# The routed down product in rounded pieces: weights, hidden rows and bias split in two, one gather per block

## The chip, the cores and the metric

The kernel runs on one core of one Trainium2 chip. What is measured is the device time of one execution in microseconds, the median of the runs of a kernel. A profiled execution has a span (first to last instruction) and a time of its own, which lies about 2 us above it.

## What is computed

x has 8 batches of 100 tokens of 256 numbers. Four layers are added to it in turn, each behind a layer norm and a tanh gate: a cross attention (A), a block of causal attention with a small mixture of experts (B), a second cross attention (C), and a mixture of 8 experts with 684 hidden numbers, of which each token uses 2. The change is in the last one:

```python
d2 = |x|^2 + |centroid|^2 - 2 x @ centroid.T        # 8 distances per token
w, sel = top_k(sqrt(max(d2, 1e-12)), 2); w = softmax(w)
for e in range(8):
    h = silu(x @ Wg[e] + bg[e]) * (x @ W1[e] + b1[e])   # 256 -> 684
    out = out + we[:, e:e+1] * (h @ W2[e] + b2[e])      # 684 -> 256
```

## The kernel before

The program is written out engine by engine: each engine runs its list in order, and semaphores (wait_ge, then_inc) tie the lists. No scheduler moves anything. TensorE is PE, VectorE DVE, ScalarE ACT, GpSimd POOL in the profile; SP issues the plain loads.

The last mixture works on blocks. A router on VectorE (route) picks two experts per token; the 1600 pairs of token and expert are sorted into NBLK = 20 blocks of 128 rows, each block with one expert. GpSimd scatters the rows to a table in memory (token_slots), SP loads a block of 128 rows at a time to XB (four buffers), and GpSimd gathers the block's weights by an indirect DMA with the row numbers WROW: gather_weights(k) brings the gate and up weights (128 rows of 2736 numbers, 1.4 MB) to RAW[k % 3], gather_down(k) the down weights (128 rows of 1536, 0.8 MB) to DOWN[k % 2].

A float32 matmul shows as two records in the profile, one of float32r (rounded, tiles of type F32R) as one. Gate and up use sums of three rounded products instead of one in float32. ScalarE rounds the weights (gu_high: RAW to GUH), VectorE subtracts (gu_low: RAW minus GUH to GUL, two halves j = 0 and 1 of 128x1368 each); the same is done with the tokens (tokens_high, tokens_low: XTH, XTL). up1(k, j) then runs, for gate and for up, one matmul that adds the bias (PICKB picks the expert's row of BROWS) and six with 342 columns: 14 in all. gated1 (ScalarE, Silu) and gate_up1 (VectorE) make the hidden rows H1T, which turn_hidden transposes with three matmuls; hidden_high (ScalarE) copies them to HTT1 as plain float32. down1(k) is six float32 matmuls of HTT1 with DOWN (the profile shows two records for each); the bias b2 is a 115th row of the first, against a row of ones. rows_out(k) (VectorE) copies the row numbers (TROW) and scales the result by the router's weight to YO; add_rows(k) (GpSimd) adds YO to the output in memory by an indirect DMA, after the earlier one has landed (rows_added).

The engines' orders in the loop over k, which the prediction needs:

- TensorE: up1(k, 0), turn_hidden(k-1, 1), turn_tokens(k+1), up1(k, 1), down1(k-1), turn_hidden(k, 0).
- ScalarE: gated1(k, 0), tokens_high(k+1), hidden_high(k-1, 1), gu_high(k+1, 0), gated1(k, 1), gu_high(k+1, 1), hidden_high(k, 0).
- VectorE: gate_up1(k, 0), tokens_low(k+1), gu_low(k+1, 0), gate_up1(k, 1), gu_low(k+1, 1), rows_out(k-1).
- GpSimd: gather_weights(k+3), add_rows(k-1), gather_down(k+1); ahead of the loop gathers 1 and 2 and gather_down(1).

up1(k, j) waits for gu_low(k, j), and gu_high(k, j) for the landing of RAW[k % 3]. RAW[k % 3] is free for gather_weights(k+3) when gu_low(k, 1) is done.

Of the kernel before, what the change touches and what calls it, by code (L numbers as in the profile page):

```python
# [35 lines left out]
DN1 = 6 * D  # L36
# [14 lines left out]
def program(nc, t):  # L51

    with ExitStack() as ctx:
# [37 lines left out]
        UNIT = sb("UNIT", [40, 8], F32R)  # L91
        SM1 = sb("SM1", [S, 2, 4])
# [7 lines left out]
        def cut(region, at, n, parts=P):  # L100
# [93 lines left out]
        RAW = [cut(RB, 0, GU1), cut(RB, GU1, GU1), cut(RQ, 0, GU1)]  # L194
        GUH = [part("GUH0", [P, 4, 2, HH], "RW", 0), part("GUH1", [P, 4, 2, HH], "RW", GU1)]
        GUL = [part("GUL0", [P, 4, 2, HH], "RW", 2 * GU1), part("GUL1", [P, 4, 2, HH], "RW", 3 * GU1)]
        DOWN = [cut(RW, 4 * GU1, DN1).rearrange("p (t c) -> p t c", t=6),
                cut(RB, 2 * GU1, DN1).rearrange("p (t c) -> p t c", t=6)]
        ROWS = part("ROWS", [S, 2, B, D + 2], "RO", 0, F32)
        RESID = part("RESID", [S, B, D], "RQ", 0, F32)  # L200
        BRAW = cut(RO, 4224, 2 * HID1, 40)
        BROWS = part("BROWS", [P, 2 * HID1], "CTX", 0)
# [4 lines left out]
        HTT1 = part("HTT1", [P, 6, P], "WK", 0, F32)  # L207
# [3 lines left out]
        at_ = 2 * GU1 + DN1  # L211
# [52 lines left out]
            weights_loaded2 down_loaded0 down_loaded1 hidden_turned rows_out_ready  # L264
# [59 lines left out]
        def raw_gu(k, j):  # L324

            return RAW[k % 3].rearrange("p (w j c) -> p w j c", w=4, j=2)[:, :, j, :]

# [6 lines left out]
        def _(sp):  # L334
# [8 lines left out]
            load(EB[:, :], t["ebias"].partition_broadcast(S), "vectors_loaded")  # L343
            for dst, name in ((IDN, "ident"), (HS, "headsum"), (CS, "rope"), (CM, "causal"),
# [84 lines left out]
            load(DOWN[0], t["W2"][0:P].rearrange("p (t c) -> p t c", t=6), "moe1_small_loaded")  # L429
# [17 lines left out]
        def _(pe):  # L447
# [499 lines left out]
            pe.wait_ge(sem["moe1_small_loaded"], 80)  # L947
# [69 lines left out]
        def _(act):  # L1017
# [35 lines left out]
            act.wait_ge(sem["vectors_loaded"], 48)  # L1053
# [308 lines left out]
            def weights_there(k):  # L1362
                if k:
                    act.wait_ge(sem[f"weights_loaded{k % 3}"], 16 * ((k + 2) // 3))
                else:
                    act.wait_ge(sem["moe1_small_loaded"], 80)

            def gu_high(k, j):
# [3 lines left out]
                act.copy(GUH[k % 2][:, :, j, :], raw_gu(k, j)).then_inc(sem["expert_weights_high_ready"], 1)  # L1372

# [13 lines left out]
            def hidden_high(k, j):  # L1387
# [3 lines left out]
                act.copy(HTT1[0:HT1, 3 * j:3 * j + 3, :],  # L1391
# [4 lines left out]
            act.wait_ge(sem["moe1_small_loaded"], 80)  # L1396
# [29 lines left out]
        def _(pool):  # L1426
# [879 lines left out]
```

## Time and profile before

| | us |
|---|---|
| median of 3 runs | 867.09 (866.02 to 868.21) |
| the profiled execution | 866.02, its span 864.2 |

| engine | busy us | share of the span |
|---|---|---|
| TensorE | 740.8 | 86% |
| VectorE | 558.0 | 65% |
| ScalarE | 414.8 | 48% |
| GpSimd | 266.5 | 31% |

The block loop runs from about 692 us to the end. A share of the whole span says little about it, since the stages before have other limits; the views of the trace of this stretch alone are what counts. In every view the second number of a row is a duration, and the part in brackets says how long the engine had stood idle before it and who ended that.

### The profile page before, as it was taken

The page shows a single profiled execution, that of the slowest core. Times are in us where ns is not written, and L with a number is a line of the kernel's source. Part 1 is how long each engine was busy: PE and PEld are TensorE (multiplying, and loading weights), DVE is VectorE, ACT ScalarE, POOL GpSimd, SP SyncE. Part 2 cuts the span into 40 slices and gives each one's busy share as a digit, 9 for nine tenths or more (in the row PEclk, how much of TensorE's full clock was granted, in tenths as well). Part 3 has the DMA queues.
Part 4 walks back from the last instruction along what each step waited for, and adds up shares of the span by engine and source line. Part 5 has one row for each costly group of instructions (what it writes and reads, how often), then busy time and mean ns, then how long its engine had stood idle before and what let it go on. Part 6 is the DMA issues. An engine that isn't in the chain of part 4 may idle for free.

```text
span 864.2 us, 13607 instructions
## 1 busy us (share of the span) xinstructions
PE 740.8 (86%) x4770; PEld 618.3 (72%) x4770; DVE 558.0 (65%) x1030; ACT 414.8 (48%) x886; POOL 266.5 (31%) x232
## 2 busy tenths in 40 slices
PE   6999999998988399989997998888993089999995
PEld 3688888888954278469974676667662089999994
DVE  3469999998459799276665566776344046556651
ACT  4544444442352189354433565666561046655561
POOL 0174544441006244400025012223213514444442
PEclk9999999999999699879999999998885589999998
DMA  7700000000150000000005665530302559999983
GB/s 242 301 2 18 18 18 18 18 1 1 40 238 0 0 2 2 1 0 1 9 1 141 145 163 132 123 87 2 118 1 67 185 190 282 312 317 314 312 246 65
DMA packets 31249, 89.35 MB, mean 103 GB/s; under 512 B 4310, under 2 KB 22038, under 8 KB 27806
## 3 DMA queue, kind: packets, MB, share of 16 engines
q1 hardware_dynamic: 21805, 42.64, 16.5%
q0 software_dynamic: 9376, 45.84, 16.4%
q8 instruction: 40, 0.66, 0.3%
q14 instruction: 28, 0.22, 0.1%
HBM read 77.25 MB, written 13.85 MB: 105 GB/s over the span
## 4 chain that ended last, share of the span: by engine, by line
PE 54%; DVE 13%; issue 5%; DMA 4%; ACT 4%; POOL 2%; POOLq 0%; SPq 0%; DVEq 0%; ACTq 0%
PE PS L449 50%; POOL token_slots L1544 2%; DMA XB<-token_slots 2%; DVE RW L1721 2%; PE PS L987 1%; DVE SM L2019 1%; DVE WK L1781 1%; PE PS L621 1%; DVE WK L1778 1%; DVE RO L1724 1%; DMA KST<-mask_rows 1%; PE PS L838 1%; PE PS L933 1%; DVE M L2028 1%; PE PS L958 1%
## 5 line engine op out<-in xcount | busy, mean ns | idle before, releaser
L1439 POOL TENSOR_TENSOR PRODL<-RW,PRODH 128x361 fp32r<-128x361 f32 x64 | 64.8, 1015 | 113.1 <-ACT PRODH L1097 109.4
L449 PE MATMUL PS<-CTXH,WKV0H 128*128 128x362 f32 x256 | 86.3, 337 | 9.5 <-DVE RW L1677 8.9
L2019 DVE TENSOR_REDUCE SM<-PS 100x1 f32<-100x362 f32 x128 | 64.8, 531 | 43.9 <-PE PS L449 43.1
L449 PE MATMUL PS<-CTXL,WKV0H 128*128 128x362 f32 x256 | 84.6, 330 | 0.0
L449 PE MATMUL PS<-CTXH,WKV0L 128*128 128x362 f32 x256 | 84.2, 329 | 0.0
L1286 ACT ACTIVATE WK<-PS 120x400 f32<-120x400 f32 (+1 forms) x96 | 48.3, 507 | 43.2 <-PE PS L449 42.3
L449 PEld LDWEIGHTS PS<-CTXH,WKV0H 128*128 128x128 f32 x256 | 48.7, 190 | 15.9 <-DVE RW L1677 11.0
L449 PE MATMUL PS<-KST,QST 97*100 97x362 f32 x128 | 53.7, 431 | 6.4 <-DMA KST<-mask_rows 3.6
L1724 DVE TENSOR_REDUCE RO<-RW 128x100 f32<-128x400 f32 x64 | 56.1, 877 | 2.2
L1097 ACT CAST PRODH<-RW 128x361 fp32r<-128x361 f32 x64 | 31.8, 496 | 53.7 <-DVE RW L1677 53.5
L1561 POOL DMA_INDIRECT out<-YO,TROW x20 | 32.0, 1598 | 79.1 <-DVE YO L2146 75.0
L2067 DVE TENSOR_TENSOR GUL<-RB,GUH 128x1368 fp32r<-128x1368 f32 x28 | 44.2, 1580 | 15.2 <-issue 10.7
L1089 ACT COPY RW<-PS 128x361 f32<-128x361 f32 x64 | 29.5, 462 | 49.3 <-PE PS L449 47.8
L449 PE MATMUL PS<-GUH,XTH 128*128 128x342 f32 x160 | 51.7, 323 | 0.0
L449 PE MATMUL PS<-GUL,XTH 128*128 128x342 f32 x160 | 51.7, 323 | 0.0
L449 PE MATMUL PS<-GUH,XTL 128*128 128x342 f32 x160 | 51.5, 322 | 0.0
L449 PEld LDWEIGHTS PS<-CTXL,WKV0H 128*128 128x128 f32 x256 | 49.0, 191 | 0.0
L449 PEld LDWEIGHTS PS<-CTXH,WKV0L 128*128 128x128 f32 x256 | 48.7, 190 | 0.0
L1519 POOL TENSOR_TENSOR OT<-STD 128x400 f32<-128x400 f32 x8 | 8.3, 1036 | 118.0 <-ACT STD L1301 118.0
L1677 DVE TENSOR_TENSOR RW<-PS,RQ 128x400 f32<-128x400 f32 x64 | 36.2, 567 | 8.4 <-PE PS L449 7.5
L2137 DVE TENSOR_TENSOR STD<-PS,SIL 128x342 f32<-128x342 f32 x40 | 20.4, 511 | 31.1 <-PE PS L449 31.1
L958 PE MATMUL PS<-IDN,XB 128*128 128x128 f32 x40 | 8.0, 283 | 36.7 <-DMA XB<-token_slots 36.7
(302 smaller groups left out, 2068.1 us busy)
## 6 DMA issues: line engine op xcount, KB each, us to landing
KST<-keys_by_head SPq DMA_DIRECT2D x24, 362.0 KB
keys_by_head<-KTHL SPq DMA_DIRECT2D x8, 724.0 KB, 3.4
CTX<-ctxT SPq DMA_DIRECT2D x16, 361.0 KB, 6.6
token_slots<-slots SPq DMA_DIRECT2D x1, 2580.0 KB, 19.5
XB<-token_slots SPq DMA_DIRECT2D x20, 129.0 KB
RW<-WGU SPq DMA_DIRECT2D x1, 2304.0 KB, 8.6
RW<-WKV SPq DMA_DIRECT2D x1, 2048.0 KB, 9.9
RB<-W SPq DMA_DIRECT2D x1, 1368.0 KB
```

Source lines behind the costliest of these rows:

```text
L449: return pe.matmul(out, lhsT, rhs, start=start, stop=stop)
L1089: act.copy(VSB[:, i % 3, 0:KV], PS[:, 4 + i % 2, 0:KV]).then_inc(sem["a_values_copied"], 1)
L1097: act.copy(PRODH[:, i % 4, 0:KV], PROD[:, i % 3, 0:KV]).then_inc(sem["a_products_high_ready"], 1)
L1286: act.activation(PTC[0:CHT[c], q % 2, c, :], PS[0:CHT[c], 2 + c, 0:4 * S], ACT.Exp).then_inc(sem["c_exp_taken"], 1)
L1439: pool.tensor_tensor(low, raw, high, ALU.subtract).then_inc(sem["a_products_low_ready"], 1)
L1544: pool.indirect_dma_start(XSC, bass.IndirectOffsetOnAxis(ap=SLOT[:, c, b:b + 1], axis=0), ROWS[:, c, b, :], None).then_inc(sem["rows_scatt ...
L1561: pool.indirect_dma_start(t["out"], bass.IndirectOffsetOnAxis(ap=TROW[:, k:k + 1], axis=0), YO[:, k % 2, :], None, compute_op=ALU.add).the ...
L1677: dve.tensor_tensor(out, k, q, ALU.mult).then_inc(sem["a_products_ready"], 1)
L1724: dve.tensor_reduce(OT0[:, ti, tok(b)], PV[:, i % 2, :].rearrange("p (c i) -> p i c", c=NC), AX_X, ALU.add).then_inc(sem["a_heads_mixed"], 1)
L2019: dve.tensor_reduce(SM1[:, q % 2, j:j + 1], PS[0:S, i % 2, 0:KVE], AX_X, ALU.max, negate=True).then_inc(sem["c_maximum_found"], 1)
L2067: dve.tensor_tensor(GUL[k % 2][:, :, j, :], raw_gu(k, j), GUH[k % 2][:, :, j, :], ALU.subtract).then_inc(sem["expert_weights_low_ready"], 1)
L2137: dve.tensor_tensor(H1T[:, j, :], PS[:, 2 * j + 1, 0:HH], SIL1[:, j, :], ALU.mult).then_inc(sem["hidden_ready"], 1)
```

## The change

The down product gets the form that gate and up have. W2 is appended to the rows of W1 (ROW1 = 4272 numbers, 2.2 MB per block), so that one gather brings all and gather_down is gone. Three new operations per block make the parts: down_high(k) on ScalarE (RAW's last 1536 columns to DNH), down_low(k) on GpSimd (RAW minus DNH to DNL), and two hidden_low1(k, j) on VectorE (the transposed rows in PSUM minus HTH1, to HTL1); hidden_high now rounds. down1(k) is one matmul for the bias and 18 of 256 columns: 19 in one accumulation. The bias b2 is loaded at the start (B2E), rounded and split behind the other biases in BROWS. RAW[k % 3] is now free only after down_low(k) too.

```diff
-DN1 = 6 * D
+ROW1 = GU1 + 6 * D
...
             load(EB[:, :], t["ebias"].partition_broadcast(S), "vectors_loaded")
+            load(B2E[:, :], t["b2"], "vectors_loaded")
...
             def down1(k):
-                pe.wait_ge(sem["hidden_high_ready"], N0 + 2 * k + 2)
+                pe.wait_ge(sem["hidden_low_ready"], N0 + 2 * k + 2)
+                pe.wait_ge(sem["down_low_ready"], k + 1)
                 if k:
-                    pe.wait_ge(sem[f"down_loaded{k % 2}"], 16 * ((k + 1) // 2))
                     pe.wait_ge(sem["rows_out_ready"], 2 * k)
+                out = PS[:, 7, 0:D]
+                mm(out, PICKB[:, k:k + 1].to_broadcast([P, P]), BROWS[:, 2 * HID1:2 * HID1 + D], True, False)
                 for x in range(6):
-                    rows = HT1 if x else HT1 + 1
-                    m = mm(PS[:, 7, 0:D], HTT1[0:rows, x, :], DOWN[k % 2][0:rows, x, :], x == 0, x == 5)
+                    hi, lo = DNH[k % 2][0:HT1, x, :], DNL[k % 2][0:HT1, x, :]
+                    mm(out, HTH1[0:HT1, x, :], hi, False, False)
+                    mm(out, HTL1[0:HT1, x, :], hi, False, False)
+                    m = mm(out, HTH1[0:HT1, x, :], lo, False, x == 5)
                 m.then_inc(sem["down_summed"], 1)
...
+            def down_high(k):
+                weights_there(k)
+                if k >= 2:
+                    act.wait_ge(sem["down_summed"], N0 + k - 1)
+                act.copy(DNH[k % 2][:, :, :], raw_down(k)).then_inc(sem["down_high_ready"], 1)
...
-            act.wait_ge(sem["zeros_set"], 8)
+            act.copy(BROWS[0:40, 2 * HID1:2 * HID1 + D], B2E[:, :]).then_inc(sem["bias_rows_ready"], 1)
...
             for k in range(NBLK + 1):
                 if k < NBLK:
+                    down_high(k)
                     gated1(k, 0)
...
-            def gather_down(k):
...
+            def down_low(k):
+                pool.wait_ge(sem["down_high_ready"], k + 1)
+                if k == 0:
+                    pool.wait_ge(sem["bias_rows_ready"], 4)
+                pool.tensor_tensor(DNL[k % 2][:, :, :], raw_down(k), DNH[k % 2][:, :, :],
+                                   ALU.subtract).then_inc(sem["down_low_ready"], 1)
...
-            gather_down(1)
             for k in range(NBLK + 1):
+                if k < NBLK:
+                    down_low(k)
                 if k + 3 < NBLK:
+                    pool.wait_ge(sem["down_low_ready"], k + 1)
                     pool.wait_ge(sem["expert_weights_low_ready"], N0 + 2 * k + 2)
                     gather_weights(k + 3)
                 if k:
                     add_rows(k - 1)
-                    if k + 1 < NBLK:
-                        gather_down(k + 1)
...
+            def hidden_low1(k, j):
+                dve.wait_ge(sem["hidden_high_ready"], N0 + 2 * k + j + 1)
+                dve.tensor_tensor(HTL1[0:HT1, 3 * j:3 * j + 3, :],
+                                  PS[0:HT1, 5 + j, 0:3 * P].rearrange("p (x c) -> p x c", x=3),
+                                  HTH1[0:HT1, 3 * j:3 * j + 3, :],
+                                  ALU.subtract).then_inc(sem["hidden_low_ready"], 1)
...
                     tokens_low(k + 1)
+                if k:
+                    hidden_low1(k - 1, 1)
                 if k + 1 < NBLK:
                     gu_low(k + 1, 0)
...
                 if k:
                     rows_out(k - 1)
+                if k < NBLK:
+                    hidden_low1(k, 0)
```

The order on GpSimd in the middle of the loop, two blocks, before. `out` is add_rows, 2736 columns are the gate and up weights, 1536 the down weights.

```order
L1561 DMA out<-YO,TROW 3360x256
L1553 DMA RB<-W,WROW 128x1536
L1548 DMA RB<-W,WROW 128x2736
L1561 DMA out<-YO,TROW 3360x256
L1553 DMA RW<-W,WROW 128x1536
L1548 DMA RQ<-W,WROW 128x2736
```

And in the changed kernel:

```order
L1577 DMA out<-YO,TROW 3360x256
L1570 TENSOR_TENSOR DNL_91<-RB,DNH_89 128x1536
L1562 DMA RB<-W,WROW 128x4272
L1577 DMA out<-YO,TROW 3360x256
L1570 TENSOR_TENSOR DNL_90<-RQ,DNH_88 128x1536
L1562 DMA RQ<-W,WROW 128x4272
```

The subtraction stands where the gather of the down weights stood, and the one gather that is left stands behind it.

VectorE, one block, before: STD is gate_up1's output H1T, SIL its input from ScalarE.

```order
L2137 TENSOR_TENSOR STD<-PS,SIL_96 128x342
L2129 TENSOR_TENSOR XTL<-PS,XTH 128x256
L2067 TENSOR_TENSOR GUL_87<-RQ,GUH_85 128x4x342
L2137 TENSOR_TENSOR STD<-PS,SIL_96 128x342
L2067 TENSOR_TENSOR GUL_87<-RQ,GUH_85 128x4x342
L2142 CAST TROW<-XB 128x1
L2146 TENSOR_SCALAR YO<-PS,XB 128x256
```

And in the changed kernel:

```order
L2153 TENSOR_TENSOR STD<-PS,SIL_101 128x342
L2145 TENSOR_TENSOR XTL<-PS,XTH 128x256
L2158 TENSOR_TENSOR HTL_100<-PS,HTH_99 114x384
L2083 TENSOR_TENSOR GUL_87<-RQ,GUH_85 128x4x342
L2153 TENSOR_TENSOR STD<-PS,SIL_101 128x342
L2083 TENSOR_TENSOR GUL_87<-RQ,GUH_85 128x4x342
L2165 CAST TROW<-XB 128x1
L2169 TENSOR_SCALAR YO<-PS,XB 128x256
L2158 TENSOR_TENSOR HTL_100<-PS,HTH_99 114x384
```

Two hidden_low1 (HTL) came in, one ahead of the first gu_low (GUL), one at the end; nothing else moved.

## Rows read from the trace of the kernel before

**Rows 1.** Chain that ended last, block loop: start, us, engine, tile, line, records

```profile
749.41 2.19 PE PS L449 x14
...
752.15 4.78 PE PS L449 x26
...
757.26 2.19 PE PS L449 x14
...
843.61 2.19 PE PS L449 x14
```

**Rows 2.** Waits from 700 to 850 us: who waited for whom, us, times, longest

```profile
PE PS L449 <- DVE GUL L2067: 0.8, 1, 0.8
```

**Rows 3.** Windows: us, busy time per engine, granted clock, DMA share, GB/s

```profile
540.00:550.00 10.00, 8.29 (x90) 5.99 (x83) 6.83 (x18) 5.74 (x14) 0.00 (x0) 1.00 0.37 79
720.00:840.00 120.00, 120.00 (x738) 114.03 (x736) 74.33 (x107) 69.02 (x108) 53.53 (x46) 1.00 0.92 301
```

**Rows 4.** Timeline, one block: start, us, engine, operation, count, idle before and its releaser

```profile
760.67 1.35 ACT L1372 CAST GUH<-RB 128x1368 fp32r<-128x1368 f32 x1
...
762.06 1.58 DVE L2067 TENSOR_TENSOR GUL<-RB,GUH 128x1368 fp32r<-128x1368 f32 x1 [1.20 <-issue]
763.56 0.51 DVE L2137 TENSOR_TENSOR STD<-PS,SIL 128x342 f32<-128x342 f32 x1
763.99 1.57 DVE L2067 TENSOR_TENSOR GUL<-RB,GUH 128x1368 fp32r<-128x1368 f32 x1
...
765.54 0.47 DVE L2146 TENSOR_SCALAR YO<-PS,XB 128x256 f32<-128x256 f32 x1
...
766.29 1.60 POOL L1561 DMA_INDIRECT out<-YO,TROW  x1 [3.71 <-DVE YO L2146]
768.20 0.97 POOL L1553 DMA_INDIRECT RB<-W,WROW  x1 [0.30 <-issue]
```

**Rows 5.** Tile QST (ns min/median/max), and a pair of its matmuls in the timeline

```profile
L449 PE MATMUL PS<-QST,KST x192: 252/267/524, 486.7 to 617.8; 101*120 101x200 f32 x128, 101*122 101x200 f32 x64
...
560.26 0.36 PE L449 MATMUL PS<-QST,KST 101*120 101x200 f32 x2
```

**Rows 6.** Three source lines on GpSimd: ns min/median/max, first and last start

```profile
L1439 POOL TENSOR_TENSOR PRODL<-RW,PRODH x64: 948/974/1232, 40.9 to 192.8; 128x361 fp32r<-128x361 f32 x64
...
L1431 POOL TENSOR_TENSOR OTL<-RO,OTH x7: 1904/1916/1937, 87.5 to 205.7; 128x800 fp32r<-128x800 f32 x7
...
L1446 POOL TENSOR_TENSOR WOUT0L<-RW,WOUT0H x2: 2399/2400/2401, 62.8 to 85.1; 128x1024 fp32r<-128x1024 f32 x2
```

**Rows 7.** Timeline in layer B, VectorE and GpSimd, two meetings

```profile
266.14 0.57 DVE L1783 TENSOR_TENSOR RQ<-RQ,WK 128x400 f32<-128x400 f32 x1
...
268.08 1.29 DVE L1783 TENSOR_TENSOR RQ<-RQ,WK 128x400 f32<-128x400 f32 x1
...
266.15 1.47 POOL L1461 TENSOR_TENSOR RQ<-WK,CS 128x400 f32<-128x400 f32 x1 [1.60 <-ACT WK L1151]
267.89 1.05 POOL L1461 TENSOR_TENSOR RQ<-WK,CS 128x400 f32<-128x400 f32 x1 [0.27 <-ACT WK L1151]
```

**Rows 8.** Timeline in layer C, GpSimd and VectorE

```profile
516.87 3.00 POOL L1507 TENSOR_TENSOR QST<-QALL,COLS 96x800 fp32r<-96x800 f32 x2
...
519.11 0.78 DVE L2028 CAST M<-SM 100x4 fp32r<-100x4 f32 x1
```

**Rows 9.** Timeline in layer A, VectorE, beside the first L1446 of rows 6

```profile
62.96 0.57 DVE L1721 TENSOR_TENSOR RW<-PS,RW 128x400 f32<-128x400 f32 x1 [0.93 <-issue]
```

**Rows 10.** Chain that ended last, ahead of the loop

```profile
683.08 8.17 DMA XB<-token_slots
...
691.26 6.91 DMA XB<-token_slots
```

**Rows 11.** Timeline of the first 16 us, SP and TensorE

```profile
3.69 0.41 SPq L336 DMA_DIRECT2D EB<-ebias  x1
...
15.27 0.94 PE L449 MATMUL PS<-XC,RW 128*128 128x400 f32 x2 [2.12 <-DMA RW<-WQ]
```

More of the change, by code:

```diff
@@ L91, in program @@
         UNIT = sb("UNIT", [40, 8], F32R)
+        B2E = sb("B2E", [40, D])
         SM1 = sb("SM1", [S, 2, 4])
@@ L192, in program @@
         CSQ = CENTS[0:S, 48:56]
-        RAW = [cut(RB, 0, GU1), cut(RB, GU1, GU1), cut(RQ, 0, GU1)]
+        RAW = [cut(RB, 0, ROW1), cut(RB, ROW1, ROW1), cut(RQ, 0, ROW1)]
         GUH = [part("GUH0", [P, 4, 2, HH], "RW", 0), part("GUH1", [P, 4, 2, HH], "RW", GU1)]
         GUL = [part("GUL0", [P, 4, 2, HH], "RW", 2 * GU1), part("GUL1", [P, 4, 2, HH], "RW", 3 * GU1)]
-        DOWN = [cut(RW, 4 * GU1, DN1).rearrange("p (t c) -> p t c", t=6),
-                cut(RB, 2 * GU1, DN1).rearrange("p (t c) -> p t c", t=6)]
+        DNH = [part("DNH0", [P, 6, D], "RW", 4 * GU1), part("DNH1", [P, 6, D], "RQ", ROW1)]
+        DNL = [part("DNL0", [P, 6, D], "RO", ROW1), part("DNL1", [P, 6, D], "RB", 2 * ROW1)]
         ROWS = part("ROWS", [S, 2, B, D + 2], "RO", 0, F32)
         RESID = part("RESID", [S, B, D], "RQ", 0, F32)
-        BRAW = cut(RO, 4224, 2 * HID1, 40)
-        BROWS = part("BROWS", [P, 2 * HID1], "CTX", 0)
+        BRAW = cut(RO, ROW1, 2 * HID1, 40)
+        BROWS = part("BROWS", [P, 2 * HID1 + D], "CTX", 0)
         XB = part("XB", [P, 4, D + 2], "Y", 0, F32)
@@ L206, in program @@
         XTL = part("XTL", [P, 2, KD, P], "SQ", 2 * KD * P)
-        HTT1 = part("HTT1", [P, 6, P], "WK", 0, F32)
+        HTH1 = part("HTH1", [P, 6, P], "WK", 0)
+        HTL1 = part("HTL1", [P, 6, P], "WK", 6 * P)
         SIL1 = part("SIL1", [P, 2, HH], "WK", 12 * P, F32)
         H1T = STD[:, :, 0:HH]
-        at_ = 2 * GU1 + DN1
+        at_ = 2 * ROW1 + 6 * D
         ROUTE = cut(RB, at_, 256)
@@ L324, in raw_gu, with raw_down @@
         def raw_gu(k, j):
-            return RAW[k % 3].rearrange("p (w j c) -> p w j c", w=4, j=2)[:, :, j, :]
+            return RAW[k % 3][:, 0:GU1].rearrange("p (w j c) -> p w j c", w=4, j=2)[:, :, j, :]
+        def raw_down(k):
+            return RAW[k % 3][:, GU1:ROW1].rearrange("p (t c) -> p t c", t=6)
         QUADS = 4 * B
@@ L428, in _ @@
             load(RAW[0], t["W1"][0:P], "moe1_small_loaded")
-            load(DOWN[0], t["W2"][0:P].rearrange("p (t c) -> p t c", t=6), "moe1_small_loaded")
             load(ROUTE, t["route"], "moe1_small_loaded")
@@ L946, in _ @@
             pe.wait_ge(sem["router_result_ready"], 3)
-            pe.wait_ge(sem["moe1_small_loaded"], 80)
+            pe.wait_ge(sem["moe1_small_loaded"], 64)
             mm(PS[0:S, 7, 0:B * 8], EARLIER, chosen, True, False)
@@ L967, in up1 @@
                     pe.wait_ge(sem["moe_turned_copied"], 10)
-                    pe.wait_ge(sem["bias_rows_ready"], 2)
+                    pe.wait_ge(sem["bias_rows_ready"], 4)
                     pe.wait_ge(sem["router_result_ready"], 7)
@@ L984, in turn_hidden @@
                 if k:
-                    pe.wait_ge(sem["hidden_high_ready"], N0 + 2 * k + j - 1)
+                    pe.wait_ge(sem["hidden_low_ready"], N0 + 2 * k + j - 1)
                 for x in range(3):
@@ L1052, in _ @@
             act.preload_act_table_set("natural_log_exp_and_others")
-            act.wait_ge(sem["vectors_loaded"], 48)
+            act.wait_ge(sem["vectors_loaded"], 64)
             norm(0)
@@ L1365, in weights_there @@
                 else:
-                    act.wait_ge(sem["moe1_small_loaded"], 80)
+                    act.wait_ge(sem["moe1_small_loaded"], 64)
             def gu_high(k, j):
@@ L1630, in _ @@
             dve.wait_ge(sem["gates_ready"], 1)
-            dve.wait_ge(sem["vectors_loaded"], 48)
+            dve.wait_ge(sem["vectors_loaded"], 64)
             for i in range(4):
@@ L2147, in rows_out @@
                                   ALU.mult).then_inc(sem["rows_out_ready"], 1)
-            dve.wait_ge(sem["bias_rows_ready"], 1)
-            dve.tensor_tensor(BROWS[32:40, :], BRAW[32:40], BROWS[32:40, :],
-                              ALU.subtract).then_inc(sem["bias_rows_ready"], 1)
+            for at in (0, 2 * HID1):
+                dve.wait_ge(sem["bias_rows_ready"], 2)
+                raw = BRAW[32:40] if at == 0 else B2E[32:40, :]
+                n = 2 * HID1 if at == 0 else D
+                dve.tensor_tensor(BROWS[32:40, at:at + n], raw, BROWS[32:40, at:at + n],
+                                  ALU.subtract).then_inc(sem["bias_rows_ready"], 1)
             gu_low(0, 0)
@@ L2239 @@
     arrays["ebias"] = a["L0_ffn_expert_bias"]
+    b2 = np.zeros((40, D), f)
+    b2[0:8] = b2[32:40] = a["L1_ffn_b2"]
+    arrays["b2"] = b2
     arrays["WQ0"] = rows(a["L0_xattn_Wq"])
```

25 lines of the change are left out of this document (8 added, 17 removed).

## The prediction, made before the changed kernel ran

> **What bounds the kernel now.** I read the chain of work first, over the last stage. Over the block loop it is TensorE alone [rows 1]: per block 26 matmul records (the 14 of the second half of gate and up, then the 12 of the down product) in 4.78 us, three transposes, the 14 of the next first half in 2.19 us, three transposes and two of the tokens. The pattern returns every 7.86 us: 843.61 less 749.41 is 12 blocks of 7.85. The waits say the same: over 150 us TensorE waits 0.8 us for VectorE, once [rows 2]. The windows show TensorE busy throughout 120 us, VectorE 74.3 (62%), ScalarE 69.0, GpSimd 53.5, the DMA share 0.92 and the granted clock 1.00, that is 2.4 GHz [rows 3]. So a shorter down product pays at once, until something else closes a longer loop.
>
> The other engines' own order has to be read too. In one block VectorE runs gu_low, gate times up, gu_low, YO (a tiny row number ahead of it) from 762.06 to 766.01 (3.95 us) [rows 4]; GpSimd's add of rows starts 0.28 us after YO and takes 1.60 us, its next operation follows 0.3 us after that [rows 4].
>
> **The down product on TensorE.** Now 12 records take 4.78 - 2.19 = 2.59 us [rows 1], 0.216 each. After: 19 fp32r matmuls of 256 columns with one record each (one of them for the bias). No row has this form. From above: fp32r with 342 columns is issued every 2.19 / 14 = 0.156 us [rows 1]; from below: 101x200 took 0.36 us for two, of which one lasts 0.267, so 0.095 apart [rows 5]. A line through both gives 0.12 at 256 columns, 19 x 0.12 = 2.28 us. TensorE's block falls to 7.86 - 2.59 + 2.28 = 7.55 us, -0.31 (bounds 0.11 and 0.13: -0.50 and -0.12). Alone this is -6.2 us over 20 blocks.
>
> **ScalarE** gets one cast of 128x1536 per block. 1368 columns take 1.35 us [rows 4], so about 1.50. Its busy time per block is now 69.0 x 7.86 / 120 = 4.5 us [rows 3]; with the cast 6.0, under 7.55. It stands right behind hidden_high, when ScalarE has nothing else; queued behind it are gated1, tokens_high and hidden_high. Gate's sum is there 1.1 us into a block, the cast ends about 2.0 us in; this delays gated1 by about 1 us, but up1's second group ends at 2.19 us, so only gate times up is some 0.4 us late, and its reader is 5 us away. Nothing on the path.
>
> **VectorE** gets two hidden_low1 of 114x384. Gate times up, 342 columns with one input in PSUM, takes 0.51 [rows 4]; 0.55 each, 1.1 us per block; with the 4.9 of now (74.3 x 7.86 / 120) 6.0 us, under 7.55. The first stands after YO and is read 5 us later; the second is needed by down1 and follows hidden_high by 0.6 us, while TensorE has the 2.19 us of up1's second half before it. Hidden.
>
> **GpSimd** loses one gather (0.97 us) and gets down_low, 128x1536 minus 128x1536, both in SBUF. 361 columns take 0.97 (median), 800 take 1.92, 1024 take 2.40 [rows 6]. All three lie on one line, 2.15 ns per further column: 2.40 + 512 x 0.00215 = 3.50 us, which I take. Bounds: 4.1 above, the 0.97 of 361 columns scaled up; 3.3 below, where no row of this kind leads, for what a longer run may save. GpSimd's block is busy 3.5 us now (53.5 x 7.86 / 120); less 0.97, plus 3.50 and three gaps of up to 0.3, about 6.9. By busy time it fits too.
>
> **What closes a longer loop** is that down_low cannot run beside gu_low. In [rows 7] two pairs with both inputs in SBUF meet. DVE at 266.14 took 0.57, and POOL, starting 0.01 later, took 1.47, where it takes 1.05 otherwise. POOL at 267.89 took its 1.05, to 268.94; DVE at 268.08 took 1.29 instead of 0.57 and ended 0.43 after POOL. So whoever comes second stands still until 0.14 us before the first ends. The same shows in [rows 8] for a POOL operation of 1.5 us: the second of the two runs from 518.4 to 519.87, and the tiny cast at 519.11 lasts 0.78 us, until then. In [rows 9] a DVE operation with only one input in SBUF starts 0.14 us after the POOL operation of 2.40 us that begins at 62.8 [rows 6], and keeps its 0.57. gu_low (RB and GUH) and down_low (RB and DNH) are of the first kind; gate times up, YO and hidden_low1 (one input in PSUM) of the second. The Trainium skill (SBUF — State Buffer, "Who interferes with whom") has the rule that a VectorE instruction with two SBUF inputs contends with a GpSimd instruction that reads SBUF, as an exclusive lock for the whole instruction. By that rule the trace agrees.
>
> Can they miss each other? GpSimd is free for down_low only after add_rows, 0.28 + 1.60 + 0.15 = 2.03 us after YO. VectorE's next gu_low starts 3.91 us after YO now (766.01 to 762.06 + 7.86) [rows 4]. The 1.9 us between do not hold 3.5 us. down_low comes first, gu_low(k+1, 0) stands behind it, and with it, in order on VectorE, gate times up, gu_low(k+1, 1) and YO; YO lets add_rows go, and add_rows the next down_low. TensorE's up1(k+1, 0) waits for the delayed gu_low. One turn of that ring:
> down_low 3.50; from its end to YO's end 3.95 - 0.14 = 3.81; to add_rows 0.28; add_rows 1.60; to down_low 0.15 (0 to 0.3, [rows 4]). Sum 9.34 us (bounds 9.0 and 10.1). If gu_low came first by a little, down_low would stand behind it and the second gu_low behind down_low: same members, same sum. The ring is longer than TensorE's 7.55, so the matmul saving vanishes, and each period costs 9.34 - 7.86 = +1.48 us.
>
> The Trainium skill (GPSIMD Engine Reference, "3.1 Elementwise — side-by-side cycle accounting", 4497 ns for a tensor_tensor of 2048 columns) would give 3.37 us for 1536 by proportion, an estimate; the period would be 9.2 and the total 2 us less.
>
> How many periods? The first add_rows waits for YO(0), which comes at the start of block 2, so the periods of blocks 1 and 2 go at 7.55: 2 x -0.31 = -0.6. The 17 from there to block 19 are ring periods, the first about half: 16.5 x 1.48 = +24.4. Block 19 has no gu_low behind it; its down product is 0.3 shorter, hidden_low1 0.55 longer: 0.
>
> **Before the loop.** XB's first two loads take 8.17 and 6.91 us beside the gathers and start the loop [rows 10]. Rows of weights become 17 KB for 11 and 6, same bytes, and gather 3 moves behind down_low(0): the first load meets longer packets (up to +3), the second an emptier queue (down to -4). TensorE's first half block lies between. +0.5 (-1 to +3). The load of B2E is one more issue on SP, like EB's 0.41 us, ahead of WQ, for which TensorE waits 2.12 us [rows 11]: +0.4 (0 to 0.4). BROWS' two more small operations lie in ScalarE's and VectorE's wait for the router. Later gathers are issued about 5 us later in a block than now, with three buffers; the DMA share falls, as the same bytes move in 9.3 us.
>
> **Sum**: -0.6 + 24.4 + 0.5 + 0.4 = +24.7 us. The profiled execution took 866.02 (span 864.2), so 890.7 for one like it; it is the fastest of three, 1.1 under their median 867.09, to which I add: 891.8.
>
> **Rivals.** (1) Faster: the two engines do not block each other here, say because a tensor_tensor of 1536 columns lets the other in between. It decides once gu_low keeps its 1.58 us beside down_low. Then TensorE bounds at 7.55: -6.2 + 0.9 + 0.2 = -5.1, 862.0. For it: no pair in the trace is held up by a POOL operation longer than 1.5 us [rows 8]. Against: none of those lets the other in before its end, though its columns are half of these. Chance 0.07. (2) The ring turns partly: down_low yields in parts, so that it and gu_low together need a microsecond less, period 8.3: 16.5 x 0.45 + 0.3 = +8, 875. Chance 0.10. (3) The ring with a slower down_low (4.1 us, and the gap of 0.3) or with a falling clock, since TensorE idles 1.8 us per block: 16.5 x 0.8 = +13 more, 905. Against the clock: at 83% busy it was 1.00 [rows 3]. Chance 0.12. (4) No block, but the gathers or add_rows (queued behind 2.2 MB, awaited by the next add_rows) bound at 7.7 to 7.9: within 0.3% of now, 867. The DMA share of 0.92 speaks for it [rows 3]. Chance 0.03.
>
> **Numbers.** Forecast 0.68, with a range of its own of 886 to 898 (period 9.1 to 9.6). To hold 8 in 10 I take half of (3) and a part of (2): 877 to 905. A measurement here tells 0.3%, 2.6 us. Slower: 0.68 + 0.10 + 0.12 = 0.90; same 0.03; faster 0.07.
>
> **What would show it.** TensorE's pattern returns every 9.3 us, with 1.8 us idle ahead of up1(k+1, 0), released by gu_low; the first gu_low of a block takes about 4 us (2.7 standing, 1.43 working), the second 1.58; down_low takes 3.5; YO waits no longer for down1; the down product, by its records, 2.3 us. Wrong, if gu_low keeps 1.58 beside a running down_low (then 862), if down_low lasts 4 us or more (then 900 and over), or if TensorE's granted clock leaves 1.00 in the loop.

## The result, and the profile after

| | before | after |
|---|---|---|
| median, us | 867.65 (866.02 to 869.59, 4 runs) | 891.05 (890.23 to 892.51, 4 runs) |
| ratio | | 1.0271 (1.0244 to 1.0298) |
| the profiled execution | 866.02, span 864.2 | 894.35, span 892.5 |

The change makes the kernel 23.4 us slower. Over the loop the chain of work is no longer TensorE's, as in [rows 1]. Its longest piece is now VectorE's gu_low (start, us, engine, tile, line):

```profile
772.13 0.37 PE PS L455
772.50 1.49 DVE GUL L2083
...
774.05 0.39 DVE YO L2169
775.92 1.25 ACT GUH L1382
777.19 4.12 DVE GUL L2083
```

This is one block of the pattern; it returns 9.2 us later (781.36 less 772.13). The chain names ScalarE's rounding ahead of the long gu_low, because no semaphore ties gu_low to down_low: what gu_low stands for inside its 4.12 us has to be read from the timeline below. The waits from 700 to 870 us, beside the single 0.8 us of [rows 2], are (who waited for whom, us, times, longest):

```profile
POOL out L1577 <- DVE YO L2169: 33.2, 17, 4.1
PEld PS L455 <- DVE GUL L2083: 27.2, 17, 1.9
PE PS L455 <- DVE GUL L2083: 23.1, 17, 1.7
```

TensorE waits once a block, 17 times, 1.4 us each. The window that answers to [rows 3] (TensorE, its weight loads, VectorE, ScalarE, GpSimd; clock, DMA share, GB/s):

```profile
720.00:840.00 120.00, 101.54 (x720) 98.10 (x719) 107.87 (x118) 76.60 (x105) 92.80 (x40) 1.00 0.79 265
```

TensorE is busy 101.5 us of 120. VectorE's records add up to 107.9, but some 33 of these (13 blocks by 2.5) are a gu_low that stands still. The timeline of one block shows it; in [rows 4] the two gu_low took 1.58 and 1.57:

```profile
766.56 4.06 POOL L1570 TENSOR_TENSOR DNL<-RB,DNH 128x1536 fp32r<-128x1536 f32 x1
...
766.75 0.56 DVE L2158 TENSOR_TENSOR HTL<-PS,HTH 114x384 fp32r<-114x384 f32 x1
...
767.98 4.09 DVE L2083 TENSOR_TENSOR GUL<-RQ,GUH 128x1368 fp32r<-128x1368 f32 x1 [0.68 <-ACT GUH L1382]
...
770.89 2.03 POOL L1562 DMA_INDIRECT RB<-W,WROW  x1 [0.27 <-POOL DNL L1570]
...
771.13 1.48 ACT L1388 CAST DNH<-RQ 128x1536 fp32r<-128x1536 f32 x1
...
772.42 1.57 DVE L2083 TENSOR_TENSOR GUL<-RQ,GUH 128x1368 fp32r<-128x1368 f32 x1
...
773.97 0.47 DVE L2169 TENSOR_SCALAR YO<-PS,XB 128x256 f32<-128x256 f32 x1
...
774.72 1.58 POOL L1577 DMA_INDIRECT out<-YO,TROW  x1 [1.80 <-DVE YO L2169]
...
775.77 4.08 POOL L1570 TENSOR_TENSOR DNL<-RQ,DNH 128x1536 fp32r<-128x1536 f32 x1
```

gu_low starts at 767.98 under a running down_low, which ends at 770.62. gu_low ends at 772.07, that is 1.45 later, so it stood for 2.5 us. The second gu_low, with no partner on GpSimd, takes 1.57. YO follows it at once, add_rows comes 0.28 after YO, and the next down_low right behind add_rows: the ring of the prediction.

**Where the time of the profiled execution lies.** The lines are XB's first load, the start of up1(1, 0) and the start of up1(19, 0):

```profile
689.78 10.09 DMA XB<-token_slots
...
709.64 2.46 PE PS L455 x14
...
873.68 2.46 PE PS L455 x14
```

The spans differ by 28.3 us. XB's first load is issued 6.7 us later than before (689.78 against 683.08, [rows 10]); the program ahead of it differs by one small load and two small operations on the bias, and from 620 to 630 us the granted clock was 0.56 in this execution and 1.00 in the one before. The other four executions of the changed kernel take 890.2 to 892.5 us, so I count this part to the execution, not to the change. It may be a cost of the change in part: in the twelve experiments below that load is issued between 683.90 and 687.78, never as early as in the trace of the kernel before. From the load's issue to up1(1, 0): 19.86 against 18.91, +0.95. From up1(1, 0) to up1(19, 0): 164.04 against 141.62, +22.4. From there to the end: 18.8 against 20.6, -1.8. Without the first part that is 21.6 of the 23.4 us between the medians. The other 1.8 us are not placed; the time ahead of the load may hold them.

### The profile page after: what moved, and what is told of

Read it like the earlier page. It is cut to its first block, busy times and chain, and to the rows that moved or that the text cites. A ratio compares the mean times of both kernels' runs of the same rounds, so it can differ in the third digit from the quotient of the medians.

```text
span 892.5 us, 13984 instructions
## 1 busy us (share of the span) xinstructions
PE 747.7 (84%) x4910; PEld 625.3 (70%) x4910; DVE 618.7 (69%) x1071; ACT 442.4 (50%) x907; POOL 335.9 (38%) x232
## 4 chain that ended last, share of the span: by engine, by line
PE 41%; DVE 25%; issue 7%; ACT 7%; DMA 3%; POOLq 0%; SPq 0%; DVEq 0%; ACTq 0%
PE PS L455 38%; DVE GUL L2083 11%; ACT GUH L1382 3%; DVE RW L1737 1%; DVE WK L1797 1%; DVE SM L2035 1%; DMA XB<-token_slots 1%; PE PS L627 1%; DVE WK L1794 1%; DMA KST<-mask_rows 1%; ACT HTH L1407 1%; DVE RO L1740 1%; DVE HTL L2158 1%; DVE STD L2153 1%; DVE YO L2169 1%
## 5 line engine op out<-in xcount | busy, mean ns | idle before, releaser
L2083 DVE TENSOR_TENSOR GUL<-RB,GUH 128x1368 fp32r<-128x1368 f32 x28 | 74.1, 2648 | 9.0 <-ACT GUH L1382 9.0
L1570 POOL TENSOR_TENSOR DNL<-RB,DNH 128x1536 fp32r<-128x1536 f32 x14 | 55.8, 3989 | 16.2 <-ACT DNH L1388 16.2
L455 PE MATMUL PS<-BROWS,PICKB 128*128 128x342 f32 (+1 forms) x100 | 35.5, 355 | 26.8 <-DVE GUL L2083 24.5
```

Of the source, the lines that this page charges most:

```text
L455: return pe.matmul(out, lhsT, rhs, start=start, stop=stop)
L1570: pool.tensor_tensor(DNL[k % 2][:, :, :], raw_down(k), DNH[k % 2][:, :, :], ALU.subtract).then_inc(sem["down_low_ready"], 1)
L2083: dve.tensor_tensor(GUL[k % 2][:, :, j, :], raw_gu(k, j), GUH[k % 2][:, :, j, :], ALU.subtract).then_inc(sem["expert_weights_low_ready"], 1)
```

## Experiments

All start from the changed kernel. The period is the time of one block in us, taken from the third to the seventeenth YO, over 14 blocks: 7.85 before, 9.25 after.

| run | us | ratio to before (95%) | period |
|---|---|---|---|
| e1, down_low on VectorE, end of block | 885.59 | 1.0177 (1.0153 to 1.0202) | 8.73 |
| e2, memsets for down_low | 878.63 | 1.0118 (1.0098 to 1.0137) | 8.38 |
| e3, gu_low with one input | 882.42 | 1.0160 (1.0140 to 1.0179) | 8.65 |
| e4, down_low of 1024 columns | 876.43 | 1.0080 (1.0058 to 1.0102) | 8.37 |
| e5, on VectorE, head of block | 866.83 | 0.9980 (0.9970 to 0.9990) | 7.80 |
| e6, as e5, two gathers | 867.05 | 0.9985 (0.9970 to 1.0000) | 7.80 |
| e7, GpSimd, behind gu_low(k+1, 1) | 898.91 | 1.0343 (1.0325 to 1.0360) | 9.69 |
| e8, copies for down_low | 902.25 | 1.0371 (1.0342 to 1.0399) | 9.98 |
| e9, on VectorE, middle of block | 868.22 | 0.9995 (0.9981 to 1.0008) | 7.80 |
| e10, as e9, two gathers | 867.50 | 0.9987 (0.9974 to 1.0001) | 7.86 |
| e11, as e2, gather ahead | 860.54 | 0.9907 (0.9887 to 0.9928) | 7.51 |
| e12, the change with two gathers | 895.73 | 1.0321 (1.0293 to 1.0349) | 9.64 |

### Is it the exclusion? Memsets instead of the subtraction, two orders

```diff
-                pool.tensor_tensor(DNL[k % 2][:, :, :], raw_down(k), DNH[k % 2][:, :, :],
-                                   ALU.subtract).then_inc(sem["down_low_ready"], 1)
+                for i, n in enumerate((6, 6, 3)):
+                    if i:
+                        pool.wait_ge(sem["down_low_ready"], 3 * k + i)
+                    pool.memset(DNL[k % 2][:, 0:n, :].bitcast(F32), 0.0).then_inc(sem["down_low_ready"], 1)
```

> The changed kernel with down_low's subtraction replaced by three memsets of DNL on GpSimd (1536, 1536 and 768 columns), so the low part of the down weights is left out of the result. The rows of before give 1.24 us for 1368 columns and 2.66 for 3072, so 1.4 + 1.4 + 0.75 and two short gaps: GpSimd is held for about as long as by down_low, 3.6 us, but reads no SBUF. Theory (exclusion through the inputs in SBUF): every gu_low takes 1.58 us, the period falls to TensorE's 7.5 to 7.6, 861 to 865. Rival A (GpSimd's time is what counts: down_low's place in its queue makes add_rows and the gather late): the period stays at 9.2, about 890.

Measured 878.63. One of gu_low's groups in e2 (ns, min/median/max):

```profile
L2085 DVE TENSOR_TENSOR GUL<-RB,GUH x18: 1566/1578/1585, 722.9 to 825.1; 128x1368 fp32r<-128x1368 f32 x18
```

Not one gu_low stands, though 28 of the 38 run beside a memset, and memsets hold GpSimd as long as down_low did. So the standing needs a reading by GpSimd, as the theory has it. But the period fell to 8.38, not to 7.55: something else closed a loop. The chain of e2 names it:

```profile
806.21 8.59 DMA out<-YO,TROW
...
815.59 2.51 POOL out L1579
818.10 1.41 POOL DNL L1573
...
819.56 1.39 POOL DNL L1573
...
821.00 0.75 POOL DNL L1573
...
822.01 0.50 POOL RQ L1562
...
823.30 8.70 DMA out<-YO,TROW
```

add_rows goes out right behind a gather of 2.2 MB and lands 8.6 us later; the next add_rows waits for it, and the memsets and the next gather stand behind that. This is rival A's mechanism, GpSimd's own order, at a smaller size. So in e11 the gather was put ahead of the memsets:

```diff
                 if k < NBLK:
-                    down_low(k)
+                    pool.wait_ge(sem["down_high_ready"], k + 1)
                 if k + 3 < NBLK:
...
                     gather_weights(k + 3)
+                if k < NBLK:
+                    down_low(k)
```

> As e2_memset (878.6 us, period 8.34), with the gather of k+3 ahead of the three memsets instead of behind them (it waits for down_high(k) and gu_low(k, 1)); the low part of the down weights is left out as there. In e2 the chain went, over two blocks (806.21 to 823.30), add_rows to its landing 8.6, wait 0.8, next add_rows' issue 2.5, memsets 3.6, gather's issue, and again add_rows: 17.1 us, since add_rows goes out 1.5 us behind a gather of 2.2 MB and the next one waits for its landing. Theory (GpSimd's order, gather right ahead of add_rows, made the 8.34): the gather is out 3.8 us earlier, add_rows meets less of it in the queue, no engine stands for another, the period falls to TensorE's 7.55 and the time to 861 to 866: the gain of the matmuls alone. Rival (the volume of the DMAs bounds at about 8.3 once TensorE is faster): 875 to 879.

Measured 860.54, period 7.51. In e11 no gu_low stands (1.57 to 1.59), and the chain is TensorE's:

```profile
768.79 4.46 PE PS L455 x33
773.26 0.33 PE PS L993 x3
773.59 2.18 PE PS L455 x14
775.77 0.33 PE PS L993 x3
```

That is 8.4 us faster than before, which needs both: no exclusion and an early gather. Of the 30.5 us between the changed kernel and e11, 12.4 come with the memsets alone and 18.1 only with the gather ahead. The loop gives 6.2 of the 8.4: from the first YO to the last it is 138.42 us, 144.58 before. Another 1.6 lie behind the last add_rows (see Block 19 below). The same bytes moved in blocks of 7.51 us, so the volume of the DMAs, the rival, does not bound at 8.3. The low part is left out here, and the gather may go that early only because a memset, unlike down_low, does not read the buffer that the gather fills. So this is a bound, not a version.

### Does the ring hold down_low's whole length?

```diff
-                pool.tensor_tensor(DNL[k % 2][:, :, :], raw_down(k), DNH[k % 2][:, :, :],
+                pool.tensor_tensor(DNL[k % 2][:, 0:4, :], raw_down(k)[:, 0:4, :], DNH[k % 2][:, 0:4, :],
...
-                    m = mm(out, HTH1[0:HT1, x, :], lo, False, x == 5)
+                    m = mm(out, HTH1[0:HT1, x, :], lo if x < 4 else hi, False, x == 5)
```

> The changed kernel with down_low shortened to 4 of the 6 pieces, 128x1024 instead of 128x1536 (the products of the last two pieces use DNH in DNL's place, so their low part is wrong). Theory (the ring holds down_low's whole length): down_low takes 2.40 us, 1.10 less, the period 9.22 - 1.10 = 8.12, the time 891.05 - 16.5 x 1.10 = 872.9 (870 to 876). Rival D (each meeting of the two engines costs a fixed amount): under 3 us less, 888 to 891. Rival A (gathers bound): no change, 891.

Measured 876.43, just outside 870 to 876. From add_rows' start to down_low's end it is 4.04 us here (766.99 to 771.03) against 5.13 in the changed kernel (774.72 to 779.85): 1.09 less. The shortest periods are 8.11 to 8.14, as expected; others are 8.2 to 9.1, and three times in 120 us add_rows waited for the earlier one's landing. Rivals D and A are out. Of the 18.2 us of the expectation 14.6 came by the medians, 16.6 by the ratios. The rest is in the longer periods; that these are e2's second loop is likely from those waits, not shown for each.

### What must the two instructions read?

In e3 gu_low gets one input in SBUF, in e8 down_low becomes copies with one. The edit of e3:

```diff
-                dve.tensor_tensor(GUL[k % 2][:, :, j, :], raw_gu(k, j), GUH[k % 2][:, :, j, :],
-                                  ALU.subtract).then_inc(sem["expert_weights_low_ready"], 1)
+                dve.tensor_scalar(GUL[k % 2][:, :, j, :], raw_gu(k, j), 0.001, None,
+                                  ALU.mult).then_inc(sem["expert_weights_low_ready"], 1)
```

> The changed kernel with gu_low's subtraction on VectorE replaced by a multiplication of RAW with a number, so it has one input in SBUF instead of two; the low part of gate's and up's weights is wrong by that. down_low stays as it is. Theory (only two inputs in SBUF on VectorE's side stand behind GpSimd's subtraction): the first gu_low of a block is no longer held (at most 1.58 us, less if one input is read faster), the period is 7.5 to 7.6, 861 to 865. Rival C (any VectorE operation that reads SBUF is held by down_low): the first of each block lasts until down_low's end plus its own time, the period stays at 8.5 to 9.2, 880 to 890.

```profile
761.42 4.03 DVE L2083 TENSOR_SCALAR GUL<-RQ 128x1368 fp32r<-128x1368 f32 x1 [0.68 <-ACT GUH L1382]
...
765.79 0.85 DVE L2083 TENSOR_SCALAR GUL<-RQ 128x1368 fp32r<-128x1368 f32 x1
```

Measured 882.42, rival C's time; my theory fell here. With one input the instruction is faster, 0.85 us for 1368 columns, and stands under down_low all the same: down_low ends at 764.71, this gu_low at 765.45. The rows of before had it already: the tiny cast of [rows 8] has one input in SBUF and took 0.78 us beside GpSimd, where its line takes 0.17 by the median. The Trainium skill (SBUF — State Buffer, "Who interferes with whom") has it that a tensor_scalar can run in a two-port mode, which contends with GpSimd as well; by that, the trace agrees. What stays free beside down_low is what has an input in PSUM: hidden_low1 keeps its 0.54 to 0.56 in all runs, and in e7 some twenty of them lie wholly inside a down_low.

e8 has e2's edit with `pool.tensor_copy(DNL[k % 2][:, 0:n, :], DNH[k % 2][:, 0:n, :])` in the memset's place.

> As the run with three memsets (878.6 us), with three copies DNH to DNL in their place (1536, 1536, 768 columns), so the low part of the down weights is wrong: GpSimd reads one SBUF tensor, not two and not none. The kernel before copies 2048 columns in 1.89 us, so 1.4 + 1.4 + 0.75, 3.7 in all. Theory 1 (GpSimd must read two SBUF tensors for the exclusion): as with memsets, gu_low 1.58 us each, 875 to 880. Theory 2 (any reading of SBUF by GpSimd excludes VectorE's two-input operation): gu_low stands for a copy's rest, up to 1.4 us at a time, first gu_low of a block 3 to 5 us, the period about 9.3, 885 to 892.

Measured 902.25, theory 2, and 10 us past its range. One gu_low from VectorE's timeline, and two copies from the chain:

```profile
777.62 4.04 DVE L2085 TENSOR_TENSOR GUL<-RB,GUH 128x1368 fp32r<-128x1368 f32 x1
...
778.73 1.49 POOL DNL L1573
...
780.27 2.72 POOL DNL L1573
```

gu_low ends at 781.66, that is 1.44 after the first copy (780.22), and the second copy, which now stands under gu_low, takes 2.72 us instead of 1.49. e2's second loop comes on top: here add_rows lands 9.1 us after its issue. So on GpSimd's side one input in SBUF is enough, and none is free.

### The same arithmetic without a partner: down_low on VectorE

down_low(k) is a dve.tensor_tensor behind hidden_low1(k, 0), the end of VectorE's block; GpSimd keeps its DMAs.

> The changed kernel with one line moved: down_low(k) runs on VectorE, behind hidden_low1(k, 0), and GpSimd has only its DMAs left. Theory (VectorE and GpSimd exclude each other while both have two inputs in SBUF, and the ring down_low, gu_low, gate times up, gu_low, YO, add_rows closes at 9.22 us): no operation is left that could stand, a gu_low takes 1.58 us, down_low about 1.77 (gu_low's 1.58 by 1536/1368), VectorE's block 5.6 + 1.8 = 7.4 us, TensorE's 7.5; the period is 7.5 to 7.9 and the time 861 to 868. Rival A (the one gather of 17 KB rows and its late issue bound the loop): the period stays near 9.2, 888 to 891. Rival B (the cast on ScalarE or the 19 matmuls cost more than they show): the period stays above 8.5, 880 or more.

Measured 885.59, 18 us past the theory's range, though down_low took 1.75 us and every gu_low 1.58. The time is rival B's (880 or more), but e5 below keeps its cast and its 19 matmuls and has a period of 7.80, so not its reason. The chain of e1:

```profile
768.83 1.68 DVE DNL L2143
...
770.76 9.95 DMA RB<-W,WROW
...
780.74 1.34 ACT GUH L1382
...
786.52 1.68 DVE DNL L2143
```

That is 17.7 us for two blocks: the buffer is given back at the end of the block, the gather lands 10 us later, and the rounding waits for it. Rival A's mechanism, a late gather, appears as soon as the ring is gone. So in e5 down_low was moved to the head of the block:

```diff
                 if k < NBLK:
+                    down_low(k)
                     gate_up1(k, 0)
...
                     hidden_low1(k, 0)
-                    down_low(k)
```

> As the run with down_low on VectorE (885.6 us, period 8.45), but down_low(k) stands at the head of VectorE's block, ahead of gate_up1(k, 0), not at its end. In that run the chain went, over two blocks, gather 9.95, rounding and VectorE's block to down_low's end 7.7, gather again: 17.7 us for 2 blocks, 8.85 each. Theory (that second loop, the buffer RAW given back late, closed it): the gather goes out about 5 us earlier, the loop falls under 7.5, the period is 7.6 to 8.0 (TensorE 7.5, add_rows' traffic), the time 862 to 870. Rival (add_rows, which lands only 7 to 9 us after its issue because it stands behind 2.2 MB, closes it): the period stays at 8.3 or more, 878 and over.

Measured 866.83, period 7.80: the theory. This is the changed arithmetic whole, 24 us faster than the change and 1.7 us faster than before, a difference within the 0.3% that the prediction takes as what a measurement tells. TensorE is busy 119.72 of 120 us, but the down product takes longer than in e11. It waits for hidden_low1, which down_low has pushed back: hidden_low1 ends at 773.25, and down1's first matmul starts at 773.30. One block earlier in the chain:

```profile
763.29 2.19 PE PS L455 x14
765.48 0.03 issue
765.52 2.50 PE PS L455 x19
```

e6 takes the gather apart into two (gate and up ahead of add_rows, down behind it).

> As e5_vectore_early, with the weights of a block gathered by two DMAs as in the kernel before (2736 and 1536 numbers a row): the first goes out when gu_low(k, 1) is done, the second behind add_rows, when down_low(k) is done. Theory (the one gather of 17 KB rows makes add_rows and the next weights late): add_rows lands in about 4 us as before, never waits for the earlier one, and the period is TensorE's 7.5 to 7.7: 861 to 866, under the kernel before. Rival (the DMA's volume bounds, 2.45 MB at the 0.92 share of before in 7.86 us, 7.2 at a share of 1.0): 7.8 to 7.9, 866 to 870, no better than the run with one gather.

Measured 867.05 with the same 7.80. That is the rival's number, but not its reason: TensorE was the bound in e5 already, and e11 moved the same bytes in 7.51. e9 moves down_low behind hidden_low1(k-1, 1), e10 does it with two gathers.

> As e5_vectore_early (866.8 us, period 7.80), with down_low(k) on VectorE moved from the head of its block to behind hidden_low1(k-1, 1), ahead of gu_low(k+1, 0). In e5 TensorE's down product began 0.31 us after the last matmul of up1(k, 1) instead of 0.16, and then took 0.2 to its second matmul instead of 0.12, in the trace right behind the end of hidden_low1(k-1, 1), which down_low had pushed back by 1.76 us. Theory (that wait is the 0.25 us between 7.80 and the forecast 7.55): the down product follows without a gap, the period is 7.55, the time 866.8 - 20 x 0.25 = 861.8 (860 to 864). Rival (the later gather, out about 2 us later than in e5, takes it back): 7.8 or more, 867 and over.

Measured 868.22. The gap goes, as the theory says:

```profile
771.68 4.45 PE PS L455 x33
```

These 33 records took 4.72 in e5. Ten of 17 periods of e9 are 7.58 to 7.63. The others reach 9.08, and the mean is 7.80 again. The waits of e9 from 720 to 840 us tell why:

```profile
POOL out L1570 <- DMA out<-YO,TROW: 27.7, 9, 4.2
```

The gather, its issue now held by a gu_low (2.07 us instead of 0.97), is out about two microseconds later in the block, and add_rows stands behind 2.2 MB again: nine times it waits for the earlier one's landing. The rival was right.

> As e9_vectore_middle, with two gathers per block as in e6. Theory: where TensorE alone bounds, one gather or two makes no difference: 7.55, 860 to 864. Rival (in e9 the one gather is late): this one is faster than e9 by 2 us or more.

Measured 867.50, so neither the theory (860 to 864) nor the rival (2 us under e9): 0.7 us is within the scatter. add_rows still waits for a landing six times, and gu_high now waits for its gather 13 times, 12.6 us in all from 700 to 870 us. Splitting the gather exchanges one wait for another; why it comes out even was not tried.

### GpSimd kept, fewer meetings by order

In e7 down_low waits for the last gu_low of the block, and the gather is taken apart into two.

```diff
                 pool.wait_ge(sem["down_high_ready"], k + 1)
+                pool.wait_ge(sem["expert_weights_low_ready"], N0 + 2 * min(k + 1, NBLK - 1) + 2)
...
-                if k < NBLK:
-                    down_low(k)
                 if k + 3 < NBLK:
...
                     gather_weights(k + 3)
+                if k < NBLK:
+                    down_low(k)
+                if k + 3 < NBLK:
+                    pool.wait_ge(sem["down_low_ready"], k + 1)
+                    gather_down(k + 3)
                 if k:
                     add_rows(k - 1)
```

> down_low stays on GpSimd, whole and with both inputs in SBUF, but waits for gu_low(k+1, 1) and stands ahead of add_rows(k-1); two gathers as in e6. So it starts when VectorE has done the last two-input operation of its block, and has about 4.4 us (7.5 less gu_low, gate times up, gu_low) until the next. Theory (the price is the meeting and the ring through YO and add_rows, not GpSimd's 3.5 us): every gu_low takes 1.58 us, down_low 3.5, the period 7.6 to 8.2, the time 862 to 873. Rival (down_low also holds VectorE's YO and hidden_low1, or GpSimd's block with 3.5 + 3 issues is too long in this order): 8.5 and over, 880 and over.

Measured 898.91, the rival. GpSimd's list is full, without a gap over 0.31 us:

```profile
760.02 3.50 POOL L1578 TENSOR_TENSOR DNL<-RB,DNH 128x1536 fp32r<-128x1536 f32 x1
763.78 2.01 POOL L1569 DMA_INDIRECT RB<-W,WROW  x1 [0.27 <-POOL DNL L1578]
766.10 2.27 POOL L1585 DMA_INDIRECT out<-YO,TROW  x1 [0.30 <-issue]
768.67 0.98 POOL L1564 DMA_INDIRECT RB<-W,WROW  x1 [0.30 <-issue]
769.68 3.48 POOL L1578 TENSOR_TENSOR DNL<-RB,DNH 128x1536 fp32r<-128x1536 f32 x1
```

769.68 less 760.02 is 9.66. Two of the three issues are longer than elsewhere (2.01 instead of 0.95, 2.27 instead of 1.58): they start under a gu_low of VectorE (763.13 to 764.97, 765.31 to 766.88) and end 0.82 and 1.49 after it. Nor were the meetings avoided: 14 of the 38 gu_low still met a down_low and took up to 3.48 us. So e7 does not show what down_low on GpSimd costs with no meeting at all.

### Was it the merged gather?

e12 issues the one gather as two, one behind the other in its place, all else as changed.

> The changed kernel with its one gather per block taken apart into two (2736 and 1536 numbers a row, one behind the other where the one stood), down_low on GpSimd as it is. Theory (the ring down_low, gu_low, gate times up, gu_low, YO, add_rows sets the 9.22 us, and the gather is not in it): the two issues lie in the 3.8 us between down_low's end and YO; the period is 9.2 to 9.4 (add_rows can be up to 0.2 late behind them), 889 to 895. Rival (merging the gathers cost part of the 23 us): under 886.

Measured 895.73, period 9.64: as a whole merging saves 4 to 5 us, and the rival (under 886) is out. The theory's range (889 to 895) was missed, since both issues start under a gu_low and take 2.03 and 1.58 us instead of 0.95 and 0.97:

```profile
766.22 2.03 POOL L1564 DMA_INDIRECT RB<-W,WROW  x1 [0.27 <-POOL DNL L1577]
768.55 1.58 POOL L1569 DMA_INDIRECT RB<-W,WROW  x1 [0.30 <-issue]
770.44 1.61 POOL L1584 DMA_INDIRECT out<-YO,TROW  x1 [0.30 <-issue]
```

GpSimd no longer waits for YO ahead of add_rows, and its list is 9.64 long, down_low to down_low. The granted clock fell too: its mean from 720 to 840 us was 0.94, and at 777.10, after a wait, 14 matmuls took 3.34 us instead of 2.19. By the traces merging saves 6.3 us from the first YO to the last (173.36 against 167.10) and 1.6 behind the last add_rows, and costs 2.8 ahead of the loop, where XB's first load takes 10.09 us with one gather and 6.73 with two (from its issue to up1(1, 0) 19.86 against 17.09).

## The prediction, point by point

**Total.** 891.8 forecast, 891.05 measured. The mechanism was right, but that the number is so close is partly luck: of the +24.7 us forecast, the trace places 21.6 (the loop 1.4 less than forecast, the end 1.8 less), and the medians lie 23.4 apart.

**TensorE.** The down product: 2.28 us forecast; in the unimpeded chain of e11 4.46 - 2.19 = 2.27. TensorE's block: 7.55 forecast, 7.51 in e11. The matmuls alone were forecast at -6.2 us, and e11's loop is 6.2 shorter. Rival 1's 862.0 is close to e11's 860.5, but only with the gather moved. With this kernel's own order, removing the exclusion gives 878.6 (e2). So rival 1 was priced without the second loop, which I had put under (4), as 7.7 to 7.9 and by the volume; it is 8.4, by the order: add_rows behind the gather.

**ScalarE and VectorE's additions.** 1.50 and 0.55 forecast, 1.48 and 0.54 to 0.56 measured. None bounds the changed kernel: where the profile's chain runs through them, gu_low stands for down_low behind them anyway.

**Exclusion and ring.** The exclusion is shown by e2 (no reading on GpSimd, no standing), the ring by e4 (1.09 us off down_low, 1.1 off the shortest periods). Member by member: down_low's end to YO's end 3.81 forecast, 3.82 measured (770.62 to 774.44); to add_rows 0.28 and 0.28; add_rows with gap and down_low 1.60 + 0.15 + 3.50 = 5.25 forecast, 5.13 measured. Sum 9.34 forecast, 9.23 measured. The term that missed is the gap of 0.15: there is next to none. down_low itself is 3.46 to 3.50 where it starts free (twice, at 702.47 and 711.49), as forecast. One thing the prediction had too narrow: it took VectorE to stand only with both inputs in SBUF. One is enough (e3), which changed nothing here, as gu_low has two.

**A sign that misled.** "Wrong, if down_low lasts 4 us or more (then 900 and over)": its records do read 4.05 to 4.13 in the loop, and the time is 891. Behind add_rows the record of down_low starts 0.5 us before add_rows' record ends, and is longer by that half microsecond. The last down_low has no gu_low left beside it and shows the same:

```profile
876.28 1.55 POOL L1577 DMA_INDIRECT out<-YO,TROW  x1 [4.10 <-DVE YO L2169]
877.29 4.08 POOL L1570 TENSOR_TENSOR DNL<-RB,DNH 128x1536 fp32r<-128x1536 f32 x1
```

**How many periods.** Blocks 1 and 2 were to go at 7.55. Block 1 did, with 7.54; block 2 took 8.60 (the first matmuls of up1 start at 709.64, 717.18 and 725.78). down_low(1) waited for ScalarE's rounding until 711.49 and ended just past gu_low's start; the next one, from 720.14, held gu_low for 1.9 us, and from then on the ring held. Then came 16 blocks at 9.24. Forecast for the stretch +23.8, measured +22.4. The early blocks cost 1.0 more, the ring 2.4 less, as each turn was 0.1 shorter, and the sum counts half a turn too many for these 18 blocks.

**Before the loop.** +0.5 and +0.4 forecast. XB's first load took 10.09 instead of 8.17 us, within the +3; to up1(1, 0) it is +0.95. TensorE's first product with WQ starts at 15.52 instead of 15.27, +0.25. **Block 19** was put at 0; the stretch from up1(19, 0) to the end is 1.8 shorter. 1.6 of it lies between the start of the last add_rows and the end: 7.92 us before (856.28 to 864.2), 6.30 in the changed kernel (886.20 to 892.5). It goes with the number of gathers: 6.3 to 6.4 in all nine runs with one gather per block, 7.9 to 8.0 in the five with two, the kernel before among them. What happens in that time no run shows.

**Signs.** TensorE's idle time ahead of up1(k+1, 0) is 1.41 by its records, 9.23 - 7.51 = 1.7 by the block; YO no longer waits for down1; the granted clock was 1.00 from 720 to 840 us.

## What to carry to other kernels

Before work is given to an idle GpSimd, ask what VectorE reads from SBUF at that time. If the two cannot be kept apart, one stands until the other is done, 2.5 us per block here; and where each also waits for the other's results, the ring through both adds up all its members. When such a ring is broken, price the next loop at once: here the place of one gather in the order was worth 18 us (e2 to e11) and 19 us (e1 to e5). The cheapest engine for an operation can be the busier one, if its other work is not stopped: 1.76 us on a VectorE that was 62% busy in the loop before (e5) beat 3.5 us on a GpSimd at 45%.

## What I had not expected of the hardware

- VectorE holds GpSimd's indirect DMAs too. An issue that starts under a running gu_low takes 2.03 instead of 0.95 us (the gather) or 2.27 instead of 1.58 (add_rows). One already under way is not held: in e5 add_rows, 769.60 to 771.17, keeps its 1.57 beside a down_low of VectorE from 770.27, which keeps its 1.76. The Trainium skill (SBUF — State Buffer, "Who interferes with whom") infers that a tensor_tensor leaves descriptor generation alone; these rows differ, and they decide.
- A VectorE instruction with one input in SBUF that runs at nearly twice the rate (0.85 us for 1368 columns, a subtraction 1.57) is held like one with two inputs (e3).
- A down_low's record behind add_rows starts about 0.5 us before add_rows' record ends (877.29 against 877.83), and is longer by it (4.08 instead of 3.50): records of GpSimd behind an indirect DMA are better read by their ends.
